# A gated recurrence on 8 cores: hh's estimate read from its true sums between two groups of products, and one semaphore for both operands of the state's scan

## The chip, the cores and the metric

One Trainium2 chip, all 8 cores, each with 16 of the 128 sequences; the cores don't talk to each other. The metric is the device time of the slowest core in microseconds, as the median of several executions.

## The reference

x is 128 sequences of 64 steps with 256 features; a gated recurrent layer runs over the steps, and its states are added to x. `vz`, `vr`, `vh` are the projections of a condition, `xz`, `xr`, `xh` those of x; each of the six and of the three U is a 256 by 256 product.

```
def step(h, xs):
    xzt, xrt, xht = xs
    z = sigmoid(xzt + h @ U_z + vz)
    r = sigmoid(xrt + h @ U_r + vr)
    hh = tanh(xht + r * h @ U + vh)
    return (1 - z) * h + z * hh
y = x + scan(step, h0=0)
```

## The kernel before

Features lie on the 128 partitions, in two halves (`NC` = 2); a state of one core is a tile of 128 by 32. Sums of 16 steps (a chunk) of one gate fill one PSUM bank, `pre[parity][g]`; the gates are R, Z and H. TensorE adds x's projections of the next chunk to the other parity's banks as fillers, two or three products in each step, while it runs the recurrence of this chunk (`project`, `FILLERS`). Every number is kept as a high and a low part in 16 bits (`u_hi`, `u_lo`, `h_hi`, `h_lo`, `rh_hi`, `rh_lo`), so that a gate's sums need three products: u_hi by the high part, u_lo by the high part, u_hi by the low part.

The programs of the five engines are written out by hand with semaphores; there is no scheduler. To shorten the way from state to state, each step first works with estimates. In the order of the data, for step t:

- TensorE multiplies u_hi alone by `rh_hi` (the group `times_u_guess(t, H)`, into a bank of its own, `hh_ps`, that ScalarE has filled ahead with the projections, `seed_guess`, four steps at a time); ScalarE takes the tanh of it (`hh_guess`); VectorE forms `q_guess` = z_guess times hh_guess and the state's high part `h_hi` = `q_guess` - `minus_s_guess`, where `minus_s_guess` = (z_guess - 1) h was made at the end of the step before (`kept`).
- From `h_hi`, TensorE multiplies u_hi for the r of the next step into `r_ps` (`times_u_guess(t + 1, R)`); ScalarE takes the sigmoid (`r_guess`); VectorE forms `rh_hi` = r_guess times h_hi, with which the next step's first group begins. These two items are the loop of the estimates.
- Meanwhile the true sums are completed. VectorE's scan `rh_row` (`low_of_rh`) makes the low part of r times h; TensorE multiplies it (L359), and ScalarE takes the true `hh` into `terms`. VectorE has put `s_less_hi` into the other half of `terms`, and a second scan, `row`, makes `h_lo` from `factors` and `terms`. Ahead of `row` stand two waits of VectorE: for ScalarE (`hh_ready`) and for VectorE's own `s_less_hi` (`h_made`). An instruction carries one wait, so the other one is an instruction of its own (L794). `h_lo` completes r's and z's sums of the next step. `h_all` then holds the exact state, and `output` adds x to it.

In the steps of `BLOCK_STEPS` (2, 12, 22, 32, 42, 52) VectorE leaves the output to a later step.

In the profile's rows `frames<-q_guess,minus_s_guess` is h_hi, `frames<-r_guess,frames` is rh_hi, `terms<-minus_s,frames` is s_less_hi, `h_wide<-q,minus_s` is h_all, `rh_terms<-pre` is r, `rh_terms<-frames` is minus_rh_hi, `terms<-pre` is hh, `factors<-z` is z_state.

Of the kernel before, what the change touches and what calls it, by code (L numbers as in the profile page):

```python
# [67 lines left out]
def gated_recurrence(nc, x, small, u_all, w_all, c_all, out):  # L68
# [4 lines left out]
    with ExitStack() as ctx:  # L73
# [75 lines left out]
        guess_half = {R: r_ps[:, 256:512], H: hh_ps[:, 256:512]}  # L149
# [19 lines left out]
        def guess_sums(t, g, n=1):  # L169

            at = t % (2 * GROUP) * NC * B
            return guess_half[g][:, at:at + n * NC * B]

        def guess_beside(t, g, m):
            return beside(guess_half[g], (t % (2 * GROUP) * NC + m) * B)
# [37 lines left out]
        projected = {g: sem(f"projected{g}") for g in (R, H)}  # L213
        guess_seeded = {g: sem(f"guess_seeded{g}") for g in (R, H)}
# [8 lines left out]
        hh_ready = sem("hh_ready")  # L223
# [18 lines left out]
        def q_guess_count(t):  # L242
            return 2 * t - 1

        def h_hi_count(t):
            return 4 * t - 1 if t else 1

        def s_less_hi_count(t):
            return 4 * t

        def q_count(t):
            return 4 * t + 1

        def h_count(t):
            return 4 * t + 2
# [19 lines left out]
        BLOCK_STEPS = range(2, T - 2, 10)  # L275
        X_LO_PIECES = {}
        x_steps = iter(range(2 * CHUNK, T))
        for t in (*range(6, 12), *range(14, 22), *range(26, 32), *range(34, 41)):
            start = next(x_steps)
            X_LO_PIECES[t] = (start, 2 if t in (6, 7, *range(26, 29)) else 1)  # L280
            if t in (6, 7, *range(26, 29)):
                next(x_steps)
        HALVED_BEFORE = {2, 4, 5, 24, 25, 41, *range(44, 52), *range(54, 62)}
        X_LO_COUNTS = (1, 3) + tuple(sum(start // CHUNK == c for start, _ in X_LO_PIECES.values())
                                                  for c in (2, 3))

        DONE = [1]
        for t in range(1, T - 1):
            if t in HALVED_BEFORE:
                DONE.append(t)  # L290
            if t not in BLOCK_STEPS and t + 1 not in HALVED_BEFORE:
# [4 lines left out]
                    ((R, HI_HI), (R, LO_HI), (H, HI_HI), (H, LO_HI), (Z, HI_HI), (R, HI_LO), (H, HI_LO),  # L296
                     (Z, LO_HI), (Z, HI_LO))
# [41 lines left out]
        def _(pool):  # L339
            nc.gpsimd.memset(frames[:], 0.0).then_inc(frames_ready, 1)  # L340
# [13 lines left out]
        def _(pe):  # L354
# [31 lines left out]
            def times_u_guess(t, g, name):  # L386
                for k in range(NC):
                    for m in range(NC):
                        out_wide, part = guess_beside(t, g, m)
                        mm = nc.tensor.matmul(out_wide, u_hi[:, g, k, m * P:(m + 1) * P], framed[name][:, k, part],  # L390
# [137 lines left out]
        def _(act):  # L528
# [69 lines left out]
            for t in range(T):  # L598
# [33 lines left out]
                if t == 0:  # L632
                    seed_guess(0, H)
# [231 lines left out]
```

## Time and profile before

| | |
|---|---|
| median of 3 runs | 142.19 us (141.96 to 142.55) |
| the profiled execution, its own time | 142.62 us |
| its span, slowest core (core 7) | 140.8 us |
| spans of the other cores | 138.3 to 139.9 us |
| busy in the span | PE 131.8, PEld 112.8, DVE 115.2, ACT 104.4, POOL 5.5 us |

The span runs from the first to the last instruction of the slowest core; 1.8 us of the execution's own time lie outside it. PE is TensorE's matmuls, PEld its weight loads, DVE VectorE, ACT ScalarE. Busy times overlap; the order of waits tells more than they do here. Until 23 us the kernel loads, scales the weights and projects the first chunk; then 62 steps of the recurrence follow, of some 1.8 us each, and a tail.

### The profile page before, as it was taken

Reading aid. Unit: us, or ns where it says so; the run is one execution under the profiler, and the core shown is the slowest. Engines: PE = TensorE matmul, PEld = TensorE weight load, DVE = VectorE, ACT = ScalarE, POOL = GpSimd, SP = SyncE. Lnnn points to the kernel's source line nnn. Section 1 sums busy time; section 2 is a strip of 40 time slices with the busy share of each in tenths; the row PEclk is TensorE's granted clock in tenths of the full one; section 3 lists DMA queues with packets and bytes.
Section 4 is the critical chain, followed back from the end, with each engine's and each line's share of the span. In section 5 each row is a group of like instructions: output and inputs, shape, how many; then the busy total and the mean of one; then the engine's idle time right before and its main releaser. Section 6 shows DMA issues by size and latency. Waiting matters only on the chain.

```text
span 140.8 us, 7435 instructions; the slowest of 8 cores (138.3 to 140.8 us)
## 1 busy us (share of the span) xinstructions
PE 131.8 (94%) x2970; PEld 112.8 (80%) x2970; DVE 115.2 (82%) x759; ACT 104.4 (74%) x561; POOL 5.5 (4%) x10
## 2 busy tenths in 40 slices
PE   7749999999999999999999999999999999999991
PEld 2349898888898888898889888888888777777771
DVE  0452747899998999998999989999899998999993
ACT  3023945788788888897888988887788787878771
POOL 7007000000000000000000000000000000000000
PEclk9985579999999999999999999999999999999997
DMA  4879300000000010000000020000000100000010
GB/s 136 180 268 258 132 0 5 9 0 5 5 0 5 7 74 7 5 0 7 5 5 0 5 84 0 5 5 0 7 5 7 74 5 5 2 5 5 2 58 21
DMA packets 2914, 4.94 MB, mean 35 GB/s; under 512 B 704, under 2 KB 832, under 8 KB 2880
## 3 DMA queue, kind: packets, MB, share of 16 engines
q1 hardware_dynamic: 2880, 4.48, 10.8%
q8 instruction: 23, 0.38, 1.1%
q14 instruction: 11, 0.09, 0.2%
HBM read 3.43 MB, written 1.05 MB: 32 GB/s over the span
## 4 chain that ended last, share of the span: by engine, by line
PE 54%; DVE 34%; DMA 5%; issue 3%; ACT 1%; SPq 1%; DVEq 0%
PE pre L412 15%; PE pre L367 15%; PE pre L359 9%; DVE row L719 6%; DVE rh_row L719 6%; PE hh_ps L390 5%; DMA c_raw<-c 5%; DVE frames L713 4%; DVE y_sb L739 4%; DVE terms L713 3%; PE r_ps L390 3%; DVE h_wide L713 3%; PE hh_ps L431 3%; DVE minus_s_guess L731 2%; PE pre L380 2%
## 5 line engine op out<-in xcount | busy, mean ns | idle before, releaser
L367 PE MATMUL pre<-frames,u_hi 128*128 128x48 f16 x756 | 45.2, 183 | 0.0
L367 PE MATMUL pre<-frames,u_lo 128*128 128x48 f16 x756 | 45.2, 183 | 0.0
L367 PEld LDWEIGHTS pre<-frames,u_hi 128*128 128x128 f16 x756 | 32.4, 96 | 0.0
L367 PEld LDWEIGHTS pre<-frames,u_lo 128*128 128x128 f16 x756 | 32.4, 96 | 0.0
L719 DVE TENSOR_TENSOR_SCAN row<-factors,terms 128x64 f16<-128x64 f32 x62 | 18.1, 291 | 6.4
L719 DVE TENSOR_TENSOR_SCAN rh_row<-h_wide,rh_terms 128x64 f16<-128x64 f32 x63 | 18.4, 292 | 1.6 <-ACT rh_terms L603 1.3
L630 ACT ACTIVATE terms<-pre 128x32 f32<-128x32 f32 x64 | 12.9, 202 | 8.7 <-PE pre L359 3.8
L359 PE MATMUL pre<-rh_row,u_hi 128*128 128x16 f16 x252 | 16.3, 173 | 2.7 <-DVE rh_row L719 0.6
L542 ACT ACTIVATE rh_terms<-frames 128x32 f32<-128x32 f16 x63 | 14.7, 233 | 4.6 <-DVE frames L713 0.3
L359 PEld LDWEIGHTS pre<-rh_row,u_hi 128*128 128x128 f16 x252 | 10.4, 96 | 9.0 <-DVE rh_row L719 5.7
L390 PE MATMUL hh_ps<-frames,u_hi 128*128 128x48 f16 x248 | 16.9, 186 | 0.2 <-DVE frames L713 0.2
L640 ACT ACTIVATE r_guess<-r_ps 128x32 f32<-128x32 f32 x62 | 12.2, 198 | 6.4 <-PE r_ps L390 0.6
L390 PE MATMUL r_ps<-frames,u_hi 128*128 128x48 f16 x248 | 16.7, 186 | 0.0
L359 PE MATMUL pre<-row,u_hi 128*128 128x16 f16 x252 | 16.2, 172 | 0.0
L739 DVE SCALAR_TENSOR_TENSOR y_sb<-h_wide,x_sb 128x32 f32<-128x32 f32 (+2 forms) x79 | 14.5, 183 | 1.9
L380 PE MATMUL pre<-row,u_hi 128*128 128x48 f16 (+1 forms) x252 | 15.5, 179 | 0.0
L627 ACT ACTIVATE factors<-z 128x32 f32<-128x32 f32 x62 | 14.4, 231 | 0.9
L412 PE MATMUL pre<-x_lo,w_hi 128*128 128x256 f32 x48 | 14.9, 355 | 0.0
L412 PE MATMUL pre<-x_hi,w_hi 128*128 128x256 f32 x48 | 14.4, 361 | 0.0
L423 PE MATMUL pre<-const-float32-0.0 128*128 128x512 f16 x32 | 13.2, 489 | 0.8 <-PEq L857 0.8
L390 PEld LDWEIGHTS r_ps<-frames,u_hi 128*128 128x128 f16 x248 | 10.3, 97 | 4.2
L603 ACT ACTIVATE rh_terms<-pre 128x32 f32<-128x32 f32 x63 | 12.4, 196 | 1.5 <-PE pre L359 1.5
(70 smaller groups left out, 260.9 us busy)
## 6 DMA issues: line engine op xcount, KB each, us to landing
x_sb<-x_t SPq DMA_DIRECT2D x4, 256.0 KB, 8.5
u_raw<-u SPq DMA_DIRECT2D x3, 256.0 KB, 3.4
c_raw<-c SPq DMA_DIRECT2D x3, 256.0 KB, 6.6
w_raw<-w SPq DMA_DIRECT2D x3, 256.0 KB, 7.8
out<-y_sb SPq DMA_DIRECT2D x3, 256.0 KB, 2.0
out<-y_sb SPq DMA_DIRECT2D x1, 192.0 KB, 1.9
out<-y_sb SPq DMA_DIRECT2D x1, 48.0 KB, 1.8
small_sb<-small SPq DMA_DIRECT2D x1, 19.0 KB, 4.9
```

What stands on the lines that cost most here:

```text
L359: mm = nc.tensor.matmul(sums(t, g)[:, m], weights[:, g, k, m * P:(m + 1) * P], moving[:, k], start=False, stop=last and k == NC - 1, skip_ ...
L367: mm = nc.tensor.matmul(out_wide, weights[:, g, k, m * P:(m + 1) * P], framed[name][:, k, part], start=False, stop=False, skip_group_check ...
L380: mm = nc.tensor.matmul(bank[:, at - before:at + B + behind], u_hi[:, g, k, m * P:(m + 1) * P], h_lo_row[:, start - before:start + B + beh ...
L390: mm = nc.tensor.matmul(out_wide, u_hi[:, g, k, m * P:(m + 1) * P], framed[name][:, k, part], start=False, stop=False, skip_group_check=True)
L412: mm = nc.tensor.matmul(chunk_sums(c, g, m), weights[:, g, k, m * P:(m + 1) * P], chunk_of(moving, c)[:, :, k], start=False, stop=False, s ...
L423: return nc.tensor.matmul(bank[:], zero.to_broadcast([P, P]), zero.to_broadcast([P, 512]), start=True, stop=True)
L542: nc.scalar.activation(minus_rh_hi, rh_hi, ACT.Identity, scale=-1.0).then_inc(minus_rh_hi_ready, 1)
L627: nc.scalar.activation(z_state, z[:], ACT.Identity, scale=STATE).then_inc(z_state_ready, 1)
L630: nc.scalar.activation(hh, sums(t, H), ACT.Tanh, scale=back_h).then_inc(hh_ready, 1)
L713: return nc.vector.scalar_tensor_tensor(out=place, in0=a, scalar=scale, in1=b, op0=ALU.mult, op1=op)
L719: return nc.vector.tensor_tensor_scan(row, flat(factors), flat(terms), 0.0, ALU.mult, ALU.add)
L739: return nc.vector.scalar_tensor_tensor(out=y, in0=h, scalar=scale, in1=x, op0=ALU.mult, op1=ALU.add)
```

## The change

- hh's estimate is no longer a group of products of its own. TensorE's u_hi products by `rh_hi` go into the true sums in `pre`, first of all in the step; ScalarE reads `hh_guess` from there; TensorE adds the u_lo products when that read is over (a new wait for `gates_ready`), and z's products by `h_lo` and the step's fillers but the last stand between. The bank `hh_ps`'s guess half, its 16 fills by ScalarE and the wait for them, and one marking matmul of TensorE (`mark_guesses(H)`) go.
- `hh` and `s_less_hi` both count up `terms_ready`, and the scan `row` waits for that alone.
- In the steps of `BLOCK_STEPS` (now 3, 14, 25, 36, 47, 58) VectorE leaves out `minus_s_guess` as well; in the step behind such a one, and in step 1, h_hi is made from the exact `minus_s` instead (`exact`). So h_hi waits there for `minus_s`, and the scan `rh_row` waits for h_all.
- The tables follow: other steps for the output's halves and for x's low parts, z's LO_HI fillers ahead of r's and hh's HI_LO, two memsets on GpSimd in place of VectorE, x's low parts of chunk 1 in two pieces in place of three.

```
-        BLOCK_STEPS = range(2, T - 2, 10)
+        BLOCK_STEPS = range(3, T - 2, 11)
...
-        HALVED_BEFORE = {2, 4, 5, 24, 25, 41, *range(44, 52), *range(54, 62)}
+        HALVED_BEFORE = {44, 45, *range(50, 58)}
...
             for _ in range(WARM_XW):
-                zeros(MARKED_LAST)
...
-            mark_guesses(H)
+                mm = zeros(MARKED_LAST)
+            mm.then_inc(banks_marked, 1)
...
                 pe.wait_ge(rh_hi_ready, t)
-                if t == 1 or t % GROUP == GROUP - 1:
-                    pe.wait_ge(guess_seeded[H], min(1 + (t + 1) // GROUP, T // GROUP))
-                times_u_guess(t, H, "rh_hi").then_inc(hh_guess_summed, 1)
+                times_u_framed(t, H, u_hi, "rh_hi").then_inc(hh_guess_summed, 1)
                 if 1 < t:
                     pe.wait_ge(z_guess_ready, t - 1)
                     times_u_h_lo(t, Z).then_inc(z_summed, 1)
-                times_u_framed(t, H, u_hi, "rh_hi")
+                project(todo, products[:-1])
+
+                pe.wait_ge(gates_ready, hh_guess_count(t))
                 times_u_framed(t, H, u_lo, "rh_hi")
-                project(todo, products[:-1])
                 pe.wait_ge(rh_lo_ready, t)
...
-                nc.scalar.activation(hh_guess[:].rearrange("p m b -> p (m b)"), guess_sums(t, H), ACT.Tanh,
-                                     scale=back_h).then_inc(gates_ready, 1)
+                nc.scalar.activation(hh_guess[:], sums(t, H), ACT.Tanh, scale=back_h).then_inc(gates_ready, 1)
...
-                nc.scalar.activation(hh, sums(t, H), ACT.Tanh, scale=back_h).then_inc(hh_ready, 1)
-
-                if t == 0:
-                    seed_guess(0, H)
-                if t % GROUP == GROUP - 2 and t + GROUP < T:
-
-                    seed_guess(t // GROUP + 1, H)
+                nc.scalar.activation(hh, sums(t, H), ACT.Tanh, scale=back_h).then_inc(terms_ready, 1)
...
+                if t - 1 in BLOCK_STEPS:
+                    dve.wait_ge(h_made, h_count(t - 1))
                 scan(rh_row[:].rearrange("p k b two -> p (k b two)"), h_wide[:, t - 1], rh_terms[:]
                      ).then_inc(rh_lo_ready, 1)
...
+                exact = t == 1 or t - 1 in BLOCK_STEPS
                 dve.wait_ge(gates_ready, hh_guess_count(t))
                 z_times(q_guess[:], hh_guess[:], z[:] if t == 1 else z_guess[:]).then_inc(s_made, 1)
                 dve.wait_ge(gates_ready, z_count(t))
...
+                combine(h_hi[:], q_guess[:], minus_s[:] if exact else minus_s_guess[:], ALU.subtract
+                        ).then_inc(h_made, 1)
...
-                combine(s_less_hi, minus_s[:], h_hi[:], ALU.subtract, scale=-1.0).then_inc(h_made, 1)
-
-                dve.wait_ge(hh_ready, t + 1)
-                dve.wait_ge(h_made, s_less_hi_count(t))
+                combine(s_less_hi, minus_s[:], h_hi[:], ALU.subtract, scale=-1.0).then_inc(terms_ready, 1)
+
+                dve.wait_ge(terms_ready, terms_count(t))
                 scan(scanned.rearrange("p kb two -> p (kb two)"), factors[:], terms[:]).then_inc(h_lo_ready, 1)
...
-                if t + 1 < T - 1:
+                if t + 1 < T - 1 and t not in BLOCK_STEPS:
                     dve.wait_ge(z_guess_ready, t)
-                    if t in BLOCK_STEPS:
-                        dve.wait_ge(h_made, h_count(t))
                     kept(minus_s_guess[:], z_guess[:], t + 1).then_inc(s_made, 1)
```

How the order on TensorE moves is seen in a step of the first chunk. Before, from the group of hh's estimate to the group of the next r's estimate:

```order
L390 MATMUL hh_ps<-frames,u_hi 128x48 [waits rh_hi_ready]
L390 MATMUL hh_ps<-frames,u_hi 128x48 x3
L380 MATMUL pre<-row,u_hi 128x48 [waits z_guess_ready]
L380 MATMUL pre<-row,u_hi 128x48 x2
L380 MATMUL pre<-row,u_hi 128x16
L367 MATMUL pre<-frames,u_hi 128x48 x4
L367 MATMUL pre<-frames,u_lo 128x48 x4
L412 MATMUL pre<-x_hi,w_hi 128x16x16 [waits seeded2]
L359 MATMUL pre<-rh_row,u_hi 128x16 [waits rh_lo_ready]
L359 MATMUL pre<-rh_row,u_hi 128x16 x3
L412 MATMUL pre<-x_hi,w_hi 128x16x16
L390 MATMUL r_ps<-frames,u_hi 128x48 [waits h_made]
```

The same stretch in the changed kernel, where L373 are the products by a high part, L386 z's by `h_lo`, L418 the fillers:

```order
L373 MATMUL pre<-frames,u_hi 128x48 [waits rh_hi_ready]
L373 MATMUL pre<-frames,u_hi 128x48 x3
L386 MATMUL pre<-row,u_hi 128x48 [waits z_guess_ready]
L386 MATMUL pre<-row,u_hi 128x48 x2
L386 MATMUL pre<-row,u_hi 128x16
L418 MATMUL pre<-x_hi,w_hi 128x16x16 [waits seeded2]
L373 MATMUL pre<-frames,u_lo 128x48 [waits gates_ready]
L373 MATMUL pre<-frames,u_lo 128x48 x3
L365 MATMUL pre<-rh_row,u_hi 128x16 [waits rh_lo_ready]
L365 MATMUL pre<-rh_row,u_hi 128x16 x3
L418 MATMUL pre<-x_hi,w_hi 128x16x16
L396 MATMUL r_ps<-frames,u_hi 128x48 [waits h_made]
```

Four matmuls are gone, and the u_lo group has moved behind the filler and behind a wait for ScalarE.

On VectorE, the end of block step 2 and the begin of step 3 before; the first row is the state's scan, and the wait for two semaphores is two instructions:

```order
L719 SCALAR_TENSOR_TENSOR row<-factors,terms 128x64 [waits h_made,hh_ready]
L713 SCALAR_TENSOR_TENSOR q<-factors,terms 128x32
L713 SCALAR_TENSOR_TENSOR frames<-r_guess,frames 128x2x16 [waits r_guess_ready]
L713 SCALAR_TENSOR_TENSOR h_wide<-q,minus_s 128x32 [waits h_made]
L731 SCALAR_TENSOR_TENSOR minus_s_guess<-z_guess,h_wide 128x32 [waits h_made,z_guess_ready]
L719 SCALAR_TENSOR_TENSOR rh_row<-h_wide,rh_terms 128x64 [waits r_ready]
L713 SCALAR_TENSOR_TENSOR q_guess<-z_guess,hh_guess 128x32 [waits gates_ready]
L731 SCALAR_TENSOR_TENSOR minus_s<-z,h_wide 128x32 [waits gates_ready]
L713 SCALAR_TENSOR_TENSOR frames<-q_guess,minus_s_guess 128x2x16 [waits s_made]
```

The same place in the changed kernel, which is block step 3 and step 4 there:

```order
L712 SCALAR_TENSOR_TENSOR row<-factors,terms 128x64 [waits terms_ready]
L706 SCALAR_TENSOR_TENSOR q<-factors,terms 128x32
L706 SCALAR_TENSOR_TENSOR frames<-r_guess,frames 128x2x16 [waits r_guess_ready]
L706 SCALAR_TENSOR_TENSOR h_wide<-q,minus_s 128x32 [waits h_made]
L712 SCALAR_TENSOR_TENSOR rh_row<-h_wide,rh_terms 128x64 [waits h_made,r_ready]
L706 SCALAR_TENSOR_TENSOR q_guess<-z_guess,hh_guess 128x32 [waits gates_ready]
L726 SCALAR_TENSOR_TENSOR minus_s<-z,h_wide 128x32 [waits gates_ready]
L706 SCALAR_TENSOR_TENSOR frames<-q_guess,minus_s 128x2x16 [waits s_made]
```

`row` waits for one semaphore in every step; `minus_s_guess` is gone from the block step; the separate wait instruction now stands ahead of `rh_row`, behind h_all.

## Rows read from the trace of the kernel before

**Rows 1.** Tile rh_row: its scans, ns min/median/max, first and last start in us.
```profile
L719 DVE TENSOR_TENSOR_SCAN rh_row<-h_wide,rh_terms x63: 285/292/293, 23.0 to 137.7; 128x64 f16<-128x64 f32 x63
```

**Rows 2.** Timeline, a late step without fillers: start us, us, engine, line.
```profile
121.32 0.29 DVE L719 TENSOR_TENSOR_SCAN rh_row<-h_wide,rh_terms 128x64 f16<-128x64 f32 x1
...
121.53 0.18 DVE L713 SCALAR_TENSOR_TENSOR q_guess<-z_guess,hh_guess 128x32 f32<-128x32 f32 x1
...
121.74 0.19 DVE L713 SCALAR_TENSOR_TENSOR frames<-q_guess,minus_s_guess 128x32 f16<-128x32 f32 x1
...
121.97 0.19 DVE L713 SCALAR_TENSOR_TENSOR terms<-minus_s,frames 128x32 f32<-128x32 f32 x1
...
122.26 0.29 DVE L719 TENSOR_TENSOR_SCAN row<-factors,terms 128x64 f16<-128x64 f32 x1
...
122.55 0.18 DVE L713 SCALAR_TENSOR_TENSOR frames<-r_guess,frames 128x32 f16<-128x32 f32 x1
...
122.91 0.20 ACT L603 ACTIVATE rh_terms<-pre 128x32 f32<-128x32 f32 x1
...
123.14 0.29 DVE L719 TENSOR_TENSOR_SCAN rh_row<-h_wide,rh_terms 128x64 f16<-128x64 f32 x1
```

**Rows 3.** The chain in order of time, 119.9 to 122 us: start, us, what.
```profile
120.15 0.21 DVE terms L713
...
120.38 0.02 DVEq L794
...
120.44 0.29 DVE row L719
```

**Rows 4.** Timeline, steps 8 and 9, with fillers.
```profile
37.38 0.19 DVE L713 SCALAR_TENSOR_TENSOR frames<-r_guess,frames 128x32 f16<-128x32 f32 x1
...
37.63 0.27 PE L390 MATMUL hh_ps<-frames,u_hi 128*128 128x48 f16 x4
...
37.74 0.25 PE L380 MATMUL pre<-row,u_hi 128*128 128x48 f16 x4
...
37.94 0.20 ACT L537 ACTIVATE hh_guess<-hh_ps 128x32 f32<-128x32 f32 x1
...
37.96 0.29 DVE L719 TENSOR_TENSOR_SCAN rh_row<-h_wide,rh_terms 128x64 f16<-128x64 f32 x1
...
38.17 0.19 DVE L713 SCALAR_TENSOR_TENSOR q_guess<-z_guess,hh_guess 128x32 f32<-128x32 f32 x1
...
38.28 0.19 DVE L731 SCALAR_TENSOR_TENSOR minus_s<-z,h_wide 128x32 f32<-128x32 f32 x1
38.30 0.26 PE L359 MATMUL pre<-rh_row,u_hi 128*128 128x16 f16 x4
38.40 0.19 DVE L713 SCALAR_TENSOR_TENSOR frames<-q_guess,minus_s_guess 128x32 f16<-128x32 f32 x1
...
38.64 0.27 PE L390 MATMUL r_ps<-frames,u_hi 128*128 128x48 f16 x4
...
38.95 0.20 ACT L640 ACTIVATE r_guess<-r_ps 128x32 f32<-128x32 f32 x1
```

**Rows 5.** The waits, VectorE's: us in total, times, longest.
```profile
DVE rh_row L719 <- ACT rh_terms L603: 1.3, 6, 0.3
```

**Rows 6.** Timeline around the end of block step 22.
```profile
63.33 0.18 DVE L713 SCALAR_TENSOR_TENSOR h_wide<-q,minus_s 128x32 f32<-128x32 f32 x1
...
63.62 0.19 DVE L731 SCALAR_TENSOR_TENSOR minus_s_guess<-z_guess,h_wide 128x32 f32<-128x32 f32 x1
...
64.03 0.29 DVE L719 TENSOR_TENSOR_SCAN rh_row<-h_wide,rh_terms 128x64 f16<-128x64 f32 x1 [0.21 <-ACT rh_terms L603]
```

**Rows 7.** Lines by form: x count | busy us, mean ns | idle us before them.
```profile
L564 ACT COPY hh_ps<-pre 128x128 f32<-128x128 f32 x16 | 4.4, 277 | 0.0
```

**Rows 8.** The chain in order of time, 14 to 23 us.
```profile
15.63 0.21 PE hh_ps L461
```

**Rows 9.** Windows of core 7: length, busy PE, PEld, DVE, ACT, POOL, PEclk, DMA share, GB/s.
```profile
105.00:138.00 33.00, 30.75 (x810) 25.43 (x809) 30.12 (x212) 26.55 (x150) 0.00 (x0) 1.00 0.05 17
```

More of the change, by code:

```diff
@@ L148, in gated_recurrence @@
         hh_ps = pb("hh_ps", [P, 512])
-        guess_half = {R: r_ps[:, 256:512], H: hh_ps[:, 256:512]}
+        r_guess_half = r_ps[:, 256:512]
         bound_ps = r_ps[:, 0:3]
@@ L384, in times_u_h_lo, with times_u_guess @@
                 return mm
-            def times_u_guess(t, g, name):
+            def times_u_guess(t, name):
                 for k in range(NC):
                     for m in range(NC):
-                        out_wide, part = guess_beside(t, g, m)
-                        mm = nc.tensor.matmul(out_wide, u_hi[:, g, k, m * P:(m + 1) * P], framed[name][:, k, part],
+                        out_wide, part = guess_beside(t, m)
+                        mm = nc.tensor.matmul(out_wide, u_hi[:, R, k, m * P:(m + 1) * P], framed[name][:, k, part],
                                               start=False, stop=False, skip_group_check=True)
@@ L414, in project @@
                                           start=False, stop=False, skip_group_check=True)
-                    if c and g != Z and part == HI_LO and m == NC - 1 and k == NC - 1:
-                        mm.then_inc(projected[g], 1)
+                    if c and g == R and part == HI_LO and m == NC - 1 and k == NC - 1:
+                        mm.then_inc(r_projected, 1)
                 return mm
@@ L547, in seed @@
                 if read > 0:
-                    ready, count = ((r_ready, read - 1), (gates_ready, z_count(read - 1)), (hh_ready, read))[g]
+                    ready, count = ((r_ready, read - 1), (gates_ready, z_count(read - 1)),
+                                    (terms_ready, terms_count(read - 1)))[g]
                     act.wait_ge(ready, count)
@@ L587, in _ @@
             seed(0, R)
-            act.wait_ge(guess_marked, 1)
+            act.wait_ge(banks_marked, 2)
             for g in (H, R, Z):
@@ L750, in _ @@
             dve.wait_ge(x_hi_ready, part_count(1))
-            for start, n in ((0, 4), (4, 4), (8, 8)):
-                low_of_x(CHUNK + start, n)
+            for start in (0, HALF):
+                low_of_x(CHUNK + start, HALF)
             dve.wait_ge(gates_ready, z_count(0))
-            dve.wait_ge(hh_ready, 1)
+            dve.wait_ge(terms_ready, terms_count(0))
             z_times(h_hi[:], hh).then_inc(h_made, 1)
@@ L773, in _ @@
                 dve.wait_ge(gates_ready, z_count(t))
-                kept(minus_s[:], z[:], t)
-                dve.wait_ge(s_made, q_guess_count(t))
-                combine(h_hi[:], q_guess[:], minus_s_guess[:], ALU.subtract).then_inc(h_made, 1)
-                if t == 1:
-                    output(slice(0, 1)).then_inc(y_ready, 1)
-                    pending = 1
+                if exact:
+                    kept(minus_s[:], z[:], t).then_inc(s_made, 1)
+                else:
+                    kept(minus_s[:], z[:], t)
+                dve.wait_ge(s_made, s_count(t))
+                combine(h_hi[:], q_guess[:], minus_s[:] if exact else minus_s_guess[:], ALU.subtract
+                        ).then_inc(h_made, 1)
                 if t in HALVED_BEFORE:
```

91 lines of the change are left out of this document (42 added, 49 removed).

## The prediction

> **What bounds the kernel now.** I read the spans of the cores first, then tile rh_row for the pace of the steps, then the timeline of single steps, and the chain for who started whom in them. The scan rh_row stands once in each step, so its row gives the pace: 63 scans, the first at 23.0, the last at 137.7 us [rows 1]. These 62 intervals of 114.7 us, 1.85 us each, are 81% of the span; what the change is worth is worth it there.
>
> A late step without fillers shows what closes the circle [rows 2]. From one rh_row to the next: q_guess 0.21 us on, h_hi 0.21, s_less_hi 0.23, the state's scan row 0.29, rh_hi 0.29 (q stands between), r on ScalarE 0.36 (minus_rh_hi, ahead of it there, waits for rh_hi), the next rh_row 0.23. Sum 1.82, which is the interval itself, 121.32 to 123.14: each of these was started by the one before it. The dearest link is s_less_hi to row: s_less_hi ends at 120.36 in the chain, row starts at 120.44, and between them stands the separate wait of L794 [rows 3]. Elsewhere VectorE goes on 0.04 us behind the end of its own result: q_guess ends at 38.36, h_hi starts at 38.40 [rows 4].
>
> A second circle is the loop of the estimates. It is seen alone in steps with three fillers, where rh_hi waits for r_guess and not for VectorE [rows 4]: rh_hi to TensorE's hh group 0.25, to hh_guess 0.31, to q_guess 0.23, to h_hi 0.23, to the r group 0.24, to r_guess 0.31, and from r_guess to rh_hi again 0.23 (as from hh_guess to q_guess). Sum 1.80. So the two circles are 0.02 us apart.
>
> Third, the six block steps. At the end of each, rh_row starts late; the trace puts it down to r, 1.3 us in all [rows 5]. In block step 22, h_all starts at 63.33, minus_s_guess at 63.62, rh_row only at 64.03, 0.41 behind the instruction ahead of it, and idle for 0.21 [rows 6]. Counted in the built program with the separate waits, the late scan is each time the 128th VectorE instruction behind the last late one.
>
> **The change, part by part.**
>
> *One semaphore for the scan row.* Removes 62 separate waits. Row then starts about 0.04 us behind s_less_hi's end in place of 0.08 [rows 3, 4]; starts are rounded, so I bound it by 0.03 and 0.06 and take 0.05. VectorE's circle falls from 1.82 to 1.77. hh is no hindrance: it is ScalarE's, ready at about the same time, and a result of ScalarE is used 0.03 behind its end (hh_guess ends at 38.14, q_guess starts at 38.17) [rows 4]. What is late next is the loop of the estimates at 1.80.
>
> *Fewer products.* A group of four goes. Groups of four follow each other by 0.11 (37.63 to 37.74) [rows 4], so TensorE has 0.1 us less per step. In steps without fillers that bought nothing before: TensorE waits there. In steps with three fillers TensorE came late to the r group, which is why the average interval without the six stalls is (114.7 - 1.3) / 62 = 1.83 and not 1.82 [rows 1, 5]. With both gone I put every step at 1.80. The loop of the estimates itself has the same links as before: u_hi's group for hh has the same shape in another bank.
>
> *The new wait of TensorE* is the part that can cost. In the times of [rows 4]: hh_guess ends at 38.14. A result of VectorE starts TensorE 0.06 behind its end (rh_hi ends at 37.57, the hh group starts at 37.63); no row shows TensorE waiting for ScalarE. I bound this by 0.03 (ScalarE to VectorE) and 0.25 (rh_hi's start to TensorE, a whole operation more), and take 0.06, the same receiver. Then u_lo starts at 38.20 and its four products let the next group start at 38.31. That group, rh_row's, starts at 38.30 now, held by the scan (37.96) and its 0.29. So it is a tie, and free. Queued behind the wait are u_lo, rh_row's group, the last filler and the r group; the other fillers are ahead of it and fill the hole. From rh_row's group to the r group it takes 0.34 with the last filler (38.30 to 38.64), so 0.01 there would reach the r group only if h_hi (ends 38.59) were not the later one, which it is by about 0.01. At 0.25 the whole step would be some 0.18 longer.
>
> *Block steps.* minus_s_guess is gone there, and the 128th instruction is now the separate wait ahead of rh_row. If the gap of 0.41 [rows 6] lies behind h_all in place of minus_s_guess, it begins earlier: h_all comes about 0.1 behind rh_hi, one VectorE operation (as minus_s 0.11 behind q_guess), and rh_row 0.58 behind rh_hi (37.38 to 37.96) [rows 4], which leaves 0.48; the gap and the separate wait (0.06 at most, above) need 0.47. So 1.3 us of stalls shrink to nothing or a little; I keep 0.1. The Trainium skill speaks against this reading: "Runtime: NRT & Kernel Launch", Instruction fetch mechanics, has an engine's code refilled in blocks of 256 instructions, the crossing mostly hidden. The trace has a late start each 128 instructions, and not hidden. By that rule the stalls would not be the code's, and moving the wait would not hide them (a rival, below).
>
> *Exact steps.* In seven steps (1 and the six behind block steps) h_hi waits for minus_s and not for q_guess: minus_s starts at 38.28, takes 0.19, plus 0.04: 38.51 in place of 38.40, 0.1 on the loop of the estimates [rows 4]. 7 x 0.1 = 0.7 us.
>
> *The rest.* ScalarE loses 16 fills of hh_ps, 4.4 us in all [rows 7], which it did between hh and r_guess while TensorE was still at the r group: nothing; had they held r_guess up, up to 4.4 us. One marking matmul goes from TensorE's unbroken work ahead of the first step, 0.21 in the chain [rows 8]; between that and nothing, if the operands behind it are not there sooner, I take 0.15. Moved outputs, x's low parts and fillers lie in gaps of VectorE and TensorE; if an x part no longer fits between h_hi and s_less_hi, VectorE's circle has 0.03 to give before it is the longer one again.
>
> **Sum.** Steps: 62 x 1.80 = 111.6, plus 0.7 exact, plus 0.1: 112.4 against 114.7, 2.3 less. Start: 0.15 less. Together 2.45. The profiled execution (span 140.8, own time 142.62) would come to span 138.35 and 140.17; it lies 0.43 above the median of the runs, so the median goes from 142.19 to **139.7 us**.
>
> **Rivals.** A measurement here tells 0.5%, 0.7 us, from no change: faster is below 141.5, slower above 142.9.
>
> 1. *The forecast*, 139.7: 0.56.
> 2. *The stalls stay*, at another instruction, or because they hang on something else than the place in VectorE's code. For: the wait ahead of rh_row has only 0.01 of room. Against: all six came at the 128th instruction. 139.7 + 1.2 = 140.9: 0.12. (The rule of "Runtime: NRT & Kernel Launch" in the Trainium skill, above, would end here.)
> 3. *The steps stay at 1.82*, because a third circle is as long as VectorE's (TensorE: scan, rh_row's group, last filler, r group). For: r group and h_hi are 0.01 apart [rows 4]. Against: the rows of the steps with three fillers close without it. 139.7 + 62 x 0.02 = 140.9: 0.11.
> 4. *The steps are shorter than 1.80*, because the links of the loop shrink when VectorE is fuller (q_guess takes 0.18 in [rows 2], 0.19 in [rows 4]). 1.78: 138.5: 0.12.
> 5. *Slower: TensorE's new wait holds it.* If a result of ScalarE reaches TensorE later than 0.06, the last filler, the r group and rh_lo's sums all slip. The first 0.02 or so are free; then each 0.01 costs 0.6 us. It eats the gain of 2.45 from 0.12 us on, and at 0.14 gives 143.4. For: nothing in the trace shows this pair, and the wait stands in each of 62 steps. Against: pairs shown take 0.03 to 0.06. 0.07.
> 6. *TensorE's clock falls.* In the late steps it was granted in full, 1.00, with TensorE busy for 30.75 of 33.0 us [rows 9]; four products of a step less and a longer hole could bring 1.2 GHz. At most its 30.75 us come again; half of that gives 155. For: nothing but the hole. Against: the late steps had holes already, at full clock. 0.02.
>
> **How the numbers follow.** Faster: all of 1 and 4, most of 2 and 3 (0.1 each): 0.88. Same: the rest of 2 and 3 and the mild end of 5: 0.06. Slower: 0.06. The range takes in rivals 2, 3 and 4 with a little room for what each is rounded to, and leaves out 5 and 6 (and with 5 the far end of TensorE's wait): 138.4 to 141.3.
>
> **What the changed profile would show.** 63 scans rh_row from about 22.8 to 135.2, late intervals of 1.80 with rh_hi started by r_guess; no wait instruction between s_less_hi and row; no waits of rh_row for r of 0.2 us in six steps; TensorE's u_lo group 0.06 behind hh_guess's end and rh_row's group as soon behind the scan as now; h_hi 0.1 later in seven steps; PEclk 1.00 until the end. I would be wrong if TensorE's wait for ScalarE stands on the chain, or if late intervals are still 1.82.

## The result, and the profile after

| | before | after |
|---|---|---|
| time, median (range), us | 142.09 (141.96 to 142.55) | 140.32 (140.19 to 140.57) |
| profiled execution: own time, span of the slowest core, us | 142.62, 140.8 | 140.19, 138.4 |
| 62 intervals between scans rh_row, the eight cores, us | 114.71 to 114.81 | 112.39 to 112.59 |
| what lies outside them (median less intervals), us | 27.35 | 27.86 |

The ratio is 0.9852, with a 95% interval of 0.9813 to 0.9891: faster by 1.5%. Both kernels were timed a second time: 139.72 us after against 142.45 before, ratio 0.9833 (0.9802 to 0.9864). The 62 intervals are 2.3 us shorter, as forecast; what lies outside them, 0.5 us longer in the first comparison, was 0.4 us shorter in the second (27.70 before, 27.27 after).

The pace, by the row that answers to [rows 1]:

```profile
L712 DVE TENSOR_TENSOR_SCAN rh_row<-h_wide,rh_terms x63: 290/292/293, 22.7 to 135.2; 128x64 f16<-128x64 f32 x63
```

A late step, by the timeline (start us, us, engine, line), answers to [rows 2] and, for the new wait, to [rows 4]:

```profile
112.96 0.19 DVE L706 SCALAR_TENSOR_TENSOR frames<-r_guess,frames 128x32 f16<-128x32 f32 x1
...
113.21 0.27 PE L373 MATMUL pre<-frames,u_hi 128*128 128x48 f16 x4
...
113.52 0.20 ACT L539 ACTIVATE hh_guess<-pre 128x32 f32<-128x32 f32 x1
113.54 0.29 DVE L712 TENSOR_TENSOR_SCAN rh_row<-h_wide,rh_terms 128x64 f16<-128x64 f32 x1
...
113.75 0.19 DVE L706 SCALAR_TENSOR_TENSOR q_guess<-z_guess,hh_guess 128x32 f32<-128x32 f32 x1
...
113.77 0.27 PE L373 MATMUL pre<-frames,u_lo 128*128 128x48 f16 x4 [0.20 <-ACT hh_guess L539]
...
113.89 0.26 PE L365 MATMUL pre<-rh_row,u_hi 128*128 128x16 f16 x4
...
113.97 0.19 DVE L706 SCALAR_TENSOR_TENSOR frames<-q_guess,minus_s_guess 128x32 f16<-128x32 f32 x1
...
114.20 0.19 DVE L706 SCALAR_TENSOR_TENSOR terms<-minus_s,frames 128x32 f32<-128x32 f32 x1
...
114.22 0.27 PE L396 MATMUL r_ps<-frames,u_hi 128*128 128x48 f16 x4
...
114.42 0.29 DVE L712 TENSOR_TENSOR_SCAN row<-factors,terms 128x64 f16<-128x64 f32 x1
...
114.53 0.20 ACT L633 ACTIVATE r_guess<-r_ps 128x32 f32<-128x32 f32 x1
...
114.76 0.19 DVE L706 SCALAR_TENSOR_TENSOR frames<-r_guess,frames 128x32 f16<-128x32 f32 x1
```

From rh_hi to rh_hi (frames<-r_guess) it is 1.80, and each link of the loop of the estimates starts as soon as the one before it ends: hh group 113.21, hh_guess 113.52, q_guess 113.75, h_hi 113.97, r group 114.22, r_guess 114.53, rh_hi 114.76. Over the whole trace rh_hi starts 0.031 to 0.033 us behind r_guess's end in each of the 62 steps; before, it followed VectorE's own q by 0.08 in the median step, 0.056 behind r_guess. So the loop of the estimates sets the pace now. (The profile's chain stays on VectorE here all the same, since VectorE is busy almost without a break; but the block steps below, in which it is idle for 0.28, take no less.) Row starts 0.22 behind the start of s_less_hi, where it was 0.29 [rows 2]. The chain, where [rows 3] had a DVEq row between the two, has none (start, us, what):

```profile
114.25 0.15 DVE terms L706
114.40 0.02 issue
114.42 0.29 DVE row L712
```

The end of a block step and the exact step behind it (steps 14 and 15, VectorE's rows alone); compare the gap ahead of rh_row in [rows 6]:

```profile
47.72 0.18 DVE L706 SCALAR_TENSOR_TENSOR h_wide<-q,minus_s 128x32 f32<-128x32 f32 x1
48.18 0.29 DVE L712 TENSOR_TENSOR_SCAN rh_row<-h_wide,rh_terms 128x64 f16<-128x64 f32 x1 [0.28 <-ACT rh_terms L602]
48.39 0.19 DVE L706 SCALAR_TENSOR_TENSOR q_guess<-z_guess,hh_guess 128x32 f32<-128x32 f32 x1
48.50 0.18 DVE L726 SCALAR_TENSOR_TENSOR minus_s<-z,h_wide 128x32 f32<-128x32 f32 x1
48.72 0.19 DVE L706 SCALAR_TENSOR_TENSOR frames<-q_guess,minus_s 128x32 f16<-128x32 f32 x1
```

Rh_row now waits for r as in any other step; the 0.28 shown as idle is the room that the missing minus_s_guess leaves. All six block steps take 1.80, where they took 2.03 to 2.10. H_hi comes 0.33 behind q_guess and not 0.22: the six exact steps take 1.90 or 1.91. Next come the new wait of TensorE (two rows: its weight loads, PEld, and its matmuls), the wait that answers to [rows 5] (us in total, times, longest), and the late window, [rows 9]:

```profile
PEld pre L373 <- ACT hh_guess L539: 10.0, 45, 0.3
...
PE pre L373 <- ACT hh_guess L539: 3.4, 17, 0.2
...
DVE rh_row L712 <- ACT rh_terms L602: 1.7, 6, 0.3
```

```profile
105.00:138.00 33.00, 27.51 (x699) 22.10 (x698) 29.11 (x192) 24.26 (x138) 0.00 (x0) 1.00 0.06 19
```

The last of the three waits is a trap. The prediction said that it would be gone; it stands at 1.7 us in six waits, more than the 1.3 of before, and costs nothing now, since the six intervals are no longer than the others. TensorE waits for hh_guess in all 62 steps (45 and 17). In the window TensorE is busy for 3.2 us less than before, but most of that is its earlier end: behind 136.5 us it does nothing more. Between 105 and 135 us, where both kernels are in the steps, it is busy for 28.14 us before and 26.96 after, 1.2 less, at the same granted clock of 1.00.

### The profile page after: what moved, and what is told of

It is laid out like the page before. It is cut to its first block, busy times and chain, and to the rows that moved or that the text cites. A ratio compares the mean times of both kernels' runs of the same rounds, so it can differ in the third digit from the quotient of the medians.

```text
span 138.3 us, 6824 instructions; the slowest of 8 cores (136.3 to 138.4 us)
## 1 busy us (share of the span) xinstructions
PE 128.2 (93%) x2721; PEld 106.5 (77%) x2721; DVE 116.9 (84%) x739; ACT 101.1 (73%) x545; POOL 5.7 (4%) x12
## 3 DMA queue, kind: packets, MB, share of 16 engines
q1 hardware_dynamic: 2880, 4.48, 11.6%
## 4 chain that ended last, share of the span: by engine, by line
DVE 77%; PE 10%; DMA 5%; issue 3%; ACT 2%; SPq 1%
DVE row L712 13%; DVE frames L706 13%; DVE rh_row L712 11%; DVE y_sb L734 8%; DVE terms L706 7%; DVE q_guess L706 5%; DMA c_raw<-c 5%; DVE minus_s L726 5%; DVE h_wide L706 5%; PE pre L418 4%; DVE minus_s_guess L726 4%; DVE q L706 4%; PE hh_ps L437 3%; DVE x_lo L742 2%; ACT rh_terms L543 1%
## 5 line engine op out<-in xcount | busy, mean ns | idle before, releaser
L373 PE MATMUL pre<-frames,u_lo 128*128 128x48 f16 x756 | 46.0, 184 | 3.4 <-ACT hh_guess L539 3.4
L373 PE MATMUL pre<-frames,u_hi 128*128 128x48 f16 x756 | 46.0, 184 | 0.2 <-DVE frames L706 0.2
L373 PEld LDWEIGHTS pre<-frames,u_lo 128*128 128x128 f16 x756 | 32.0, 96 | 11.1 <-ACT hh_guess L539 10.0
L373 PEld LDWEIGHTS pre<-frames,u_hi 128*128 128x128 f16 x756 | 32.0, 96 | 4.5 <-DVE frames L706 0.3
L386 PE MATMUL pre<-row,u_hi 128*128 128x48 f16 (+1 forms) x252 | 15.4, 179 | 0.0
L418 PE MATMUL pre<-x_hi,w_hi 128*128 128x256 f32 x48 | 14.8, 365 | 0.0
L418 PE MATMUL pre<-x_lo,w_hi 128*128 128x256 f32 x48 | 14.2, 350 | 0.0
L734 DVE SCALAR_TENSOR_TENSOR y_sb<-h_wide,x_sb 128x32 f32<-128x32 f32 (+2 forms) x66 | 12.5, 190 | 1.9
L418 PE MATMUL pre<-x_hi,w_lo 128*128 128x256 f32 x48 | 14.1, 346 | 0.0
L539 ACT ACTIVATE hh_guess<-pre 128x32 f32<-128x32 f32 x62 | 12.3, 198 | 0.9
L602 ACT ACTIVATE rh_terms<-pre 128x32 f32<-128x32 f32 x63 | 11.6, 183 | 1.6 <-PE pre L365 1.6
```

Source lines behind the costliest of these rows:

```text
L373: mm = nc.tensor.matmul(out_wide, weights[:, g, k, m * P:(m + 1) * P], framed[name][:, k, part], start=False, stop=False, skip_group_check ...
L386: mm = nc.tensor.matmul(bank[:, at - before:at + B + behind], u_hi[:, g, k, m * P:(m + 1) * P], h_lo_row[:, start - before:start + B + beh ...
L418: mm = nc.tensor.matmul(chunk_sums(c, g, m), weights[:, g, k, m * P:(m + 1) * P], chunk_of(moving, c)[:, :, k], start=False, stop=False, s ...
L734: return nc.vector.scalar_tensor_tensor(out=y, in0=h, scalar=scale, in1=x, op0=ALU.mult, op1=ALU.add)
```

## The experiments

**Controls: both kernels unchanged.**

> The kernel before, unchanged, once more: how the start and the clock's rise scatter from execution to execution. My theory: the 62 intervals between scans rh_row are 114.7 us again on every core, and what lies outside them scatters by some tenths of a us with the moment at which the granted clock rises (15.6 to 19.4 us on the cores of the first profile). Rival (the rise is fixed by what the kernel does): the rise falls in the same place on the same cores as in the first profile, and the part outside the intervals is 27.35 us again within 0.1.

> The changed kernel, unchanged, once more. My theory: 62 intervals of together 112.5 us, 2.2 to 2.3 us less than before, and a start that by itself is 0.15 to 0.2 us shorter; the half us that the median lost outside the intervals is chance of the clock's rise, so several cores rise before 17 us this time and the median comes to 139.7 to 140.1. Rival (the change itself delays the rise): the rise lies behind 18.5 us on six or more cores again, and the median stays at 140.2 to 140.5.

The intervals came again: 114.67 to 114.81 us before and 112.35 to 112.54 after, on the eight cores. The clock rose on other cores at other times: at 16.5 to 19.3 us before and at 16.4 to 19.2 after (first profile of after: 16.9 to 19.2). Over all profiled cores of the runs of this study (but the one with more zeros), the time from TensorE's first product of c to its first projection has a median of 6.2 us with the marking matmul (40 cores) and 5.8 without it (64 cores). The first rh_row comes at 21.5 and at 21.7 us in the mean, with a standard deviation of 0.9 and 0.7: the product of c began 0.3 later in the runs without the marking matmul, which nothing here explains, and in both groups each us by which the clock rises later behind the first projection moves the first rh_row by 0.43 us (correlation 0.99). So the half us lost in the first comparison lies within the scatter of the start, and the second comparison turned it round. For the same reason it is luck that the median of this run meets the forecast to 0.02.

**One part alone: one semaphore for the state's scan.**

```
-                combine(s_less_hi, minus_s[:], h_hi[:], ALU.subtract, scale=-1.0).then_inc(h_made, 1)
-                dve.wait_ge(hh_ready, t + 1)
-                dve.wait_ge(h_made, s_less_hi_count(t))
+                combine(s_less_hi, minus_s[:], h_hi[:], ALU.subtract, scale=-1.0).then_inc(terms_ready, 1)
+                dve.wait_ge(terms_ready, terms_count(t))
...
+                dve.wait_ge(frames_ready, 4)
                 dve.wait_ge(h_made, q_count(t))
```

> The kernel before with one part of the change alone: one semaphore counts both operands of the state's scan. A wait that is always met is put ahead of h_all, so that the count of VectorE's instructions is as before and the block stalls stay where they are. My theory: the 33 or so intervals of 1.81 to 1.82 become 1.80 (the loop of the estimates), the two dozen of 1.83 to 1.85 (three fillers) stay, since TensorE is late there, and the six stalls stay: 114.7 becomes 114.1 us, the time 0.6 us less (ratio 0.996). Rival (the steps stay at 1.82, a third circle): 114.7, no difference. Rival (the steps go below 1.80): 113.5 or less.

The 62 intervals took 114.04 to 114.17 us on the eight cores; the time is 141.67 us, ratio to before 0.9961 (0.9933 to 0.9989). Late intervals take 1.80, steps with three fillers still up to 1.87, and the six stalls stay.

**The other part alone: the true sums.**

```
-                times_u_guess(t, H, "rh_hi").then_inc(hh_guess_summed, 1)
+                times_u_framed(t, H, u_hi, "rh_hi").then_inc(hh_guess_summed, 1)
...
-                times_u_framed(t, H, u_hi, "rh_hi")
-                times_u_framed(t, H, u_lo, "rh_hi")
                 project(todo, products[:-1])
+                pe.wait_ge(gates_ready, hh_guess_count(t))
+                times_u_framed(t, H, u_lo, "rh_hi")
```

> The kernel before with the other part alone: the estimate of hh is read from its true sums between the u_hi and u_lo products, with the new wait of TensorE; hh_ps, its fills and its marking matmul are gone; the state's scan waits for two semaphores and the block steps are as before. My theory: VectorE's circle of 1.82 is what is left, so late steps stay at 1.82, the two dozen steps of 1.83 to 1.85 become 1.82, the stalls stay: 114.7 becomes 114.2 us, and the start is 0.15 less: time 0.5 to 0.7 us less. Rival (TensorE's new wait holds the step): late intervals of 1.83 or more and the time equal or longer. Rival (four products fewer bring nothing): 114.7. On the start: if the missing marking matmul delays the clock's rise, most cores rise behind 18.5 us here as in the changed kernel.

The 62 intervals took 114.19 to 114.34 us; the time is 141.62 us, ratio 0.9965 (0.9940 to 0.9989). All normal steps take 1.81 to 1.83, and the six stalls stay. The two parts alone bring 0.65 and 0.46 us in the intervals; with both, the normal steps lose 1.8: before, 114.74 less 1.1 of stalls (the worth of the stalls by a run below) is 1.833 a step; now, 112.45 less 0.6 of exact steps is 1.804. Alone, each is stopped by what the other one shortens: with one semaphore, TensorE's work still holds the steps with three fillers; with fewer products, VectorE's circle of 1.82 holds every step.

**TensorE held up longer at its new wait.**

```
                 pe.wait_ge(gates_ready, hh_guess_count(t))
+                nc.tensor.matmul(pre[t // CHUNK % 2][H][:].rearrange("p t m b -> p (t m b)")[:, 0:256],
+                                 zero.to_broadcast([P, P]), zero.to_broadcast([P, 256]),
+                                 start=False, stop=False, skip_group_check=True)
                 times_u_framed(t, H, u_lo, "rh_hi")
```

> The changed kernel with one product of zeros (256 columns, 0.11 us at the full clock) more on TensorE in each step, between its new wait for ScalarE's hh_guess and the u_lo products: as if hh_guess reached TensorE 0.11 us later. It adds zeros to sums, so what is computed is the same. My theory (a tie: the first 0.02 are free, behind that each 0.01 costs a step 0.01): each step 0.09 longer, the 62 intervals 112.45 + 5.5 = 118 us, the time 145. Rival (VectorE's slack of 0.03 between its circle and the loop of the estimates and the hole ahead of the r group take up most of it): 0.03 to 0.06 a step, 2 to 4 us. Rival (TensorE's gate has plenty of room): below 1 us.

```profile
112.32 0.20 ACT L542 ACTIVATE hh_guess<-pre 128x32 f32<-128x32 f32 x1
112.34 0.29 DVE L715 TENSOR_TENSOR_SCAN rh_row<-h_wide,rh_terms 128x64 f16<-128x64 f32 x1
...
112.58 0.28 PE L499 MATMUL pre<-const-float32-0.0 128*128 128x256 f16 x1 [0.20 <-ACT hh_guess L542]
...
112.70 0.26 PE L373 MATMUL pre<-frames,u_lo 128*128 128x48 f16 x4
...
113.12 0.26 PE L396 MATMUL r_ps<-frames,u_hi 128*128 128x48 f16 x4
```

U_lo starts 0.12 later (112.70 in place of 112.58), and the r group 0.78 behind the scan in place of 0.68. Most steps take 1.88, the 62 intervals 116.7 to 117.0 us, and the time is 144.9 us (ratio to before 1.0187, 1.0140 to 1.0234). The steps are 0.07 longer in the mean, between the theory (0.09) and the first rival (up to 0.06). If what lies beyond the free room costs a step as much as it is late, as forecast, some 0.05 of the 0.12 is free; this one delay can't tell the two apart.

**Where the stalls went: the code moved by two places.**

```
+            for always in (frames_ready, ones_ready, exponent_ready):
+                dve.wait_ge(always, 1)
             dve.wait_ge(r_ready, 1)
             combine(rh_hi[:], h_all[:, 0], r, ALU.mult).then_inc(rh_hi_ready, 1)
```

> The changed kernel with two separate waits that are always met on VectorE ahead of the first rh_hi, and nothing else. They move each later VectorE instruction by two places in its code: the instruction that is the 128th behind the last late one is then rh_hi of a block step, and no longer the separate wait ahead of rh_row. My theory (the stall belongs to the place in VectorE's code, and the instruction there starts no earlier than 0.39 us behind the start of the one ahead of it): rh_hi of steps 3, 14, 25, 36, 47 and 58 starts 0.39 behind q in place of 0.13, so these six steps take 2.06 in place of 1.80, and the 62 intervals 114.0 in place of 112.45 us: time 1.5 us more than the changed kernel. Rival (the stalls were those of the block steps' order, a missing output or a wait for h_all): the six steps stay at 1.80 and the time stays.

The 62 intervals took 112.40 to 112.49 us, with no late start anywhere; the time is 140.94 us, ratio to before 0.9893 (0.9853 to 0.9933). My theory of the stalls falls here: rh_hi stands at the 128th place, 0.13 behind q, and is on time.

**The block step's end on one wait, without exact steps.**

```
-                if t - 1 in BLOCK_STEPS:
-                    dve.wait_ge(h_made, h_count(t - 1))
...
-                exact = t == 1 or t - 1 in BLOCK_STEPS
+                exact = t == 1
...
-                combine(h_all[:, t], q[:], minus_s[:], ALU.subtract).then_inc(h_made, 1)
+                combine(h_all[:, t], q[:], minus_s[:], ALU.subtract).then_inc(
+                    z_guess_ready if t in BLOCK_STEPS else h_made, 1)
...
-                if t + 1 < T - 1 and t not in BLOCK_STEPS:
-                    dve.wait_ge(z_guess_ready, t)
+                if t + 1 < T - 1:
+                    dve.wait_ge(z_guess_ready, z_guess_count(t))
```

> The changed kernel with minus_s_guess put back into the block steps, in the place of the separate wait ahead of rh_row (so that it is the 128th instruction), on one wait: in a block step h_all counts on the semaphore of z_guess. No step but step 1 is exact then. My theory: minus_s_guess starts no earlier than 0.39 behind h_all's start, that is at 1.72 in a step where rh_row starts at 1.80, and rh_row follows 0.11 behind, 0.03 late; the steps behind block steps take 1.80 in place of 1.90. Six times 0.07 less: the 62 intervals 112.0 in place of 112.45 us, the time 0.4 us less than the changed kernel's. Rival (the gap stands behind minus_s_guess, as in the kernel before): the six stalls of 0.2 are back, 0.6 us more than the changed kernel.

The 62 intervals took 111.80 to 111.86 us; the time is 139.58 us (139.18 to 141.06), ratio to before 0.9816 (0.9770 to 0.9861). The intervals gained 0.6 on the changed kernel and not 0.4: minus_s_guess, at the 128th place, started 0.22 behind h_all's start and not 0.39. This too speaks against a gap that the place alone makes.

**Place in the code, or order of the instructions?** First the kernel before with its code sliding by one place from block step to block step; then the kernel before, its places kept, but with no separate wait directly ahead of minus_s_guess; then the changed kernel with the old order.

```
                 if t not in BLOCK_STEPS:
+                    if t - 1 in BLOCK_STEPS:
+                        dve.wait_ge(frames_ready, 4)
                     dve.wait_ge(h_made, h_count(t))
```

> The kernel before with one separate wait more, always met, in each step behind a block step. So the code slides by one place from block step to block step: the 128th instruction is rh_row in block step 2, minus_s_guess in 12, the separate wait in 22, h_all in 32, rh_hi in 42, q in 52. Theory A (the place in VectorE's code makes the stall): rh_row starts 0.39 behind minus_s_guess in step 2 alone; later the late start wanders ahead, and at rh_hi in step 42 and q in step 52 it stands as a gap of 0.39 in place of 0.11 to 0.13. Theory B (the order at a block step's end makes it: separate wait, minus_s_guess, rh_row): the gap of 0.39 to 0.45 between minus_s_guess and rh_row stands in all six block steps, and 62 intervals are 114.7 us.

The 62 intervals took 114.83 to 114.95 us; there is one run, of 142.46 us. Theory B falls: the late start wanders from block step to block step, as theory A has it. But it does not go by A's rule, as the gaps differ. The chain in step 12 (DVEq is the separate wait):

```profile
42.49 0.02 DVEq L815
42.51 0.40 issue
42.91 0.19 DVE minus_s_guess L731
```

Minus_s_guess comes 0.42 behind the separate wait, not 0.07. In step 52 q is late, behind the separate wait ahead of row:

```profile
115.56 0.02 DVEq L794
115.58 0.04 issue
115.63 0.29 DVE row L719
115.92 0.09 issue
116.01 0.19 DVE q L713
```

In step 22, where the separate wait itself stands at the place, nothing is late (1.84). In step 62, 128 instructions behind the q of step 52, there is one more late start: row, the state's scan, 0.42 behind its separate wait and not 0.06; that interval takes 2.17.

```
+                if t in BLOCK_STEPS:
+                    dve.wait_ge(frames_ready, 4)
-                combine(h_all[:, t], q[:], minus_s[:], ALU.subtract).then_inc(h_made, 1)
+                combine(h_all[:, t], q[:], minus_s[:], ALU.subtract).then_inc(
+                    z_guess_ready if t in BLOCK_STEPS else h_made, 1)
...
-                    dve.wait_ge(z_guess_ready, t)
-                    if t in BLOCK_STEPS:
-                        dve.wait_ge(h_made, h_count(t))
+                    dve.wait_ge(z_guess_ready, z_guess_count(t))
```

> The kernel before with minus_s_guess of the block steps on one wait (h_all counts there on the semaphore of z_guess), and the separate wait, always met, ahead of h_all in its place: each later instruction stands at the same place of the code as before, rh_row at the 128th. Theory A (the place in the code): the six gaps of 0.39 between minus_s_guess and rh_row stay, though minus_s_guess starts 0.06 earlier; intervals of 1.98 to 2.05. Theory B (a separate wait directly ahead of minus_s_guess makes it): no gaps, the six steps take 1.82, the 62 intervals 113.4 in place of 114.7 us.

The 62 intervals took 113.63 to 113.75 us; the block steps take 1.82 to 1.84, without a gap; there is one run, of 140.62 us. Rh_row is still the 128th, and on time. The separate wait that is always met stands 0.56 to 0.60 ahead of rh_row here, further than in any late start, so whether a wait that is already met can make one is not shown.

```
-                exact = t == 1 or t - 1 in BLOCK_STEPS
+                exact = t == 1
...
-                if t + 1 < T - 1 and t not in BLOCK_STEPS:
+                if t + 1 < T - 1:
                     dve.wait_ge(z_guess_ready, t)
+                    if t in BLOCK_STEPS:
+                        dve.wait_ge(h_made, h_count(t))
```

> The changed kernel with the end of the block steps as in the kernel before: a separate wait for h_all, minus_s_guess, rh_row; no exact steps but step 1. One instruction more in each period of 11 steps, so the code slides from block step to block step here too. Theory B (that order makes the stall): rh_row starts 0.39 behind minus_s_guess in all six block steps, 0.2 late, and the 62 intervals are 112.9 to 113.1 us. Theory A (the place in the code): no two block steps alike, the late start at the separate wait in step 3, at h_all in 14, rh_hi in 25, q in 36, row in 47, s_less_hi in 58. If neither is seen (all steps at 1.80, 62 intervals of 111.8), the stall hangs on something that the changed kernel has no more.

Neither theory holds: the 62 intervals took 111.79 to 111.87 us and all six block steps 1.80, though the old order is back; there is one run, of 138.95 us, beside 142.72 of the kernel before. Here the 128th place lies at the block step's separate wait or ahead of it, and the separate waits ahead of row are gone.

**A third theory.** In all late starts so far a separate wait, for a result that VectorE had only just finished, stands shortly ahead of the place, and the late instruction starts 0.42 to 0.52 us behind the start of that wait. The same kernel with fewer x pieces and half outputs slides the other way:

```
-        for t, n in [(t, 1 + (t in (26, 27))) for t in (*range(6, 14), *range(15, 23), *range(26, 34), *range(37, 43))]:
+        for t, n in [(t, 1 + (t in (6, 7, 15, 16, *range(26, 30), 37, 38))) for t in (*range(6, 12), *range(15, 21), *range(26, 32), *range(37, 41))]:
...
-        HALVED_BEFORE = {44, 45, *range(50, 58)}
+        HALVED_BEFORE = {44, 45, *range(50, 56)}
```

> The changed kernel with the block steps' end as in the kernel before (separate wait for h_all, minus_s_guess, rh_row) and no exact steps but step 1, as in the run before this one, but with two x pieces or half outputs fewer in each period of 11 steps, taken as doubles or whole: 127 instructions in place of 129, so the code slides the other way, and the 128th instruction is the separate wait in block step 3, minus_s_guess in 14, rh_row in 25, q_guess behind it in 36, minus_s in 47, h_hi in 58. Theory C (the place in the code costs only where a separate wait stands shortly ahead of it: the first instruction behind the place starts 0.42 to 0.52 us behind the separate wait's start, as all late starts of the kernel before and of the sliding one do): minus_s_guess of step 14 0.42 behind the separate wait in place of 0.07, so step 14 takes 2.09 us; rh_row of step 25 comes 0.46 behind it, 2.02 us; step 36 at most 0.05 longer; steps 3, 47 and 58 at 1.80. The 62 intervals 112.3 us. Rival (the changed kernel lost the stalls for another reason, and a separate wait has nothing to do with it): all six at 1.80, 62 intervals of 111.8 us.

Steps 14 and 25, by the chain:

```profile
47.60 0.02 DVEq L805
47.62 0.40 issue
48.02 0.19 DVE minus_s_guess L724
```

```profile
67.67 0.02 DVEq L805
67.69 0.04 issue
67.73 0.19 DVE minus_s_guess L724
67.92 0.20 issue
68.12 0.30 DVE rh_row L712
```

The late instructions start 0.42 and 0.45 behind the separate wait. The two steps take 2.09 and 2.01 us, q_guess behind step 36 comes 0.05 late, and steps 3, 47 and 58 are on time. The 62 intervals took 112.30 to 112.52 us; there is one run, of 139.77 us. Theory C forecast each of these, and its rival, all six steps at 1.80, falls. The table gives the late starts in us; "late by" is against the same instruction in steps without a late start.

| kernel, step | separate wait | late instruction | from the one to the other | late by |
|---|---|---|---|---|
| before, 22 | L813, 63.56 | rh_row, 64.03 | 0.47 | 0.23 |
| sliding, 2 | L815, 23.89 | rh_row, 24.39 | 0.50 | 0.25 |
| sliding, 12 | L815, 42.49 | minus_s_guess, 42.91 | 0.42 | 0.36 |
| sliding, 42 | L794, 97.15 | rh_hi, 97.64 | 0.49 | 0.13 |
| sliding, 52 | L794, 115.56 | q, 116.01 | 0.45 | 0.18 |
| sliding, 62 | L794, 133.99 | row, 134.41 | 0.42 | 0.36 |
| sliding back, 14 | L805, 47.60 | minus_s_guess, 48.02 | 0.42 | 0.36 |
| sliding back, 25 | L805, 67.67 | rh_row, 68.12 | 0.45 | 0.21 |

**More zeros in the set-up**, to keep the clock up:

```
-MARKING, WARM_BOUND, WARM_V, WARM_XW = 8, 4, 1, 2
+MARKING, WARM_BOUND, WARM_V, WARM_XW = 8, 6, 1, 2
...
+            for _ in range(2):
+                zeros(MARKED_LAST)
             pe.wait_ge(small_loaded, 16)
```

> The changed kernel with four products of zeros more in the set-up, two ahead of the bound and two behind it, where TensorE waits for u and c (0.21 us each at the full clock, 0.43 at half). My theory (the start is set by when the granted clock rises, and it fell at 7 to 10 us behind a hole of TensorE): with less of a hole the clock falls later or not at all on some cores, and their first rh_hi comes 0.5 to 1.5 us sooner; the time is 0.3 to 1.0 us less than the changed kernel's. Rival (the zeros are in the way of c's products, or the clock falls anyway): the time is the same or up to 0.5 us more. The 62 intervals stay at 112.45.

There is no gain: the time is 139.96 us (ratio to before 0.9821, 0.9791 to 0.9851). On three cores the clock fell only at 10.4 to 11.6 us (on the others at 7.8 to 9.4), but there it rose at 17.2 to 18.5, and the first rh_row stands at 21.7 us in the mean, as without the zeros.

## Why the prediction came out right, and where its steps missed

The forecast was 139.7 us; 140.32 and 139.72 were measured, and the intervals were 112.45 against 112.4. By its steps:

- **One semaphore and fewer products**: as predicted. VectorE's circle fell below the loop of the estimates (row comes 0.07 sooner, where 0.05 was taken), and every normal step takes 1.80. Each part alone gave what the same two circles say, 0.65 and 0.46 us.
- **TensorE's new wait**: a tie, as predicted. TensorE starts 0.055 us behind hh_guess's end in every step (0.06 taken). The free room beyond it was put too small: some 0.05 and not 0.02, by the run that held TensorE up.
- **Exact steps**: 0.10 each in six, as predicted; step 1 takes 1.99 and not the 1.90 of the sum.
- **Block steps: the size was right and the reason wrong, so the size was luck.** The step said that any instruction at the 128th place starts some 0.4 behind the one ahead of it, and that the new order leaves room for it, 0.48 against 0.47. With two places more, with minus_s_guess at the place and with the old order in the changed kernel there was no gap to hide. What costs is the place together with a separate wait shortly ahead of it, from which the 0.42 to 0.52 run. The change put the separate wait of each block step at the place itself, where it starts on time (step 22 of the sliding kernel, step 3 of the other). It also took away the 62 separate waits ahead of row, which made other late starts in the sliding kernel. So the room of 0.01, which rival 2 built on, was never what it hung on. That the separate wait keeps the engine from taking in the code ahead of time would explain it; the runs show where and how long, not how.
- "Runtime: NRT & Kernel Launch", Instruction fetch mechanics, of the Trainium skill has code refilled in blocks of 256 instructions, the crossing mostly hidden. The prediction set the trace against it. On the spacing the measurement decides: in every kernel that has late starts they stand 128 instructions apart, or a multiple of it, counted with the separate waits. On "mostly hidden" the trace agrees more than the prediction did: no start is late at a place without a separate wait shortly ahead, and so none in the whole changed kernel. That the places are refills of code is not shown.
- **The start**: the term of -0.15 is the one that was mis-sized. TensorE's stretch from the first product of c to the first projection got shorter, by 0.4 us in the median, but the first rh_row did not come sooner: it moves with the begin of the product of c and with the rise of the clock, which scatter by more. On the median the time outside the intervals was 0.5 longer once and 0.4 shorter once.

The version on one wait without the exact steps is ahead of both kernels by its 62 intervals, 111.8 us against 112.45 and 114.74; so is the changed kernel with the old order (111.8, one run). Both are without the 0.6 us of the six exact steps. By time the first is 0.9816 of the kernel before, the changed kernel 0.9833, and the intervals of the two ratios overlap.

## What to carry to other kernels

Where two limits of a step are 0.02 us apart, lift both: the two parts alone brought 0.65 and 0.46 us, together 1.8. Count separate wait instructions, not only waits: here one cost 0.07 us where its result was awaited, and 0.1 to 0.4 more where one of the 128th places lay just behind it; letting the second operand count up the first one's semaphore removes it. A theory that fits six equal stalls has been seen at one place only; slide the code by one instruction a period, and it is tried at six.

## What the runs showed of the hardware

At each 128th place VectorE started the instruction no sooner than 0.42 to 0.52 us behind a separate wait that stood one to four instructions ahead. With no separate wait shortly ahead it started on time, at all 17 such places of three kernels (two places more, one wait, old order). TensorE started 0.054 to 0.056 us behind the end of the ScalarE result that it waits for, in 62 steps of the changed kernel; VectorE 0.031 to 0.033. The granted clock of the set-up fell to 0.50 (1.2 GHz) at 7 to 12 us, behind waits of TensorE for u and c, and rose to 1.00 (2.4 GHz) at 15.3 to 19.5 us (once at 21.0), differently on each core and in each execution of the same kernel; a rise that came 1 us later behind the first projection moved the first step by 0.43 us.
